# New order of every engine's steps in an attention stage and an expert stage, with five row buffers in place of three

## What was changed

In both of the first two phases the lines of every engine's loop get a new order and in part new offsets. The steps themselves do the same work on the same data. The ring of buffers for weighed rows has five places instead of three; two new buffers of 128 x 1024 are made for it, and the waits before a buffer is written again go back five experts. The recurrence is not touched. Left out below: the new loops of VectorE and GpSimd in the attention phase and of ScalarE and GpSimd in the second, which are of the same kind.

```diff
@@ -366,21 +366,21 @@
                 for dy in range(2):
                     mm = pe.matmul(bank(0)[:, 0:D], ones[:, :], w["pew"][:, dy * D:dy * D + D], start=(dy == 0), stop=(dy == 1))
                 mm.then_inc(s["pe_summed"], 1)
-                for i in range(0, PAIR + 2):
-                    on(i - 2, spread_values, 1)
-                    on(i, turn_x)
-                    on(i - 2, spread_values, 0)
-                    on(i - 2, score)
-                    on(i, embed)
-                    on(i - 1, turn_hn)
-                    on(i - 2, turn_p)
-                    on(i - 1, reduce_rows)
-                    on(i - 2, average)
-                    on(i - 1, query)
-                    on(i - 2, turn_a)
-                    on(i - 1, turn_sr)
-                    on(i - 1, keys_and_values)
-                    on(i - 2, project)
+                for i in range(-2, PAIR + 1):
+                    on(i - 1, turn_p)
+                    on(i - 1, average)
+                    on(i, query)
+                    on(i - 1, turn_a)
+                    on(i, turn_sr)
+                    on(i, keys_and_values)
+                    on(i - 1, project)
+                    on(i, spread_values, 1)
+                    on(i + 2, turn_x)
+                    on(i, spread_values, 0)
+                    on(i, score)
+                    on(i + 2, embed)
+                    on(i + 1, turn_hn)
+                    on(i + 1, reduce_rows)
 
...
@@ -488,21 +488,21 @@
                     act.activation(aT[:, :], both_banks(4), ACT.Copy).then_inc(s["aT_kept"], 1)
 
                 load_table(act, "exp")
-                for i in range(-2, PAIR + 2):
-                    on(i - 2, exponent)
-                    on(i - 1, norm_n)
-                    on(i, square_h)
-                    on(i - 1, keep_hn)
-                    on(i - 2, keep_p)
-                    on(i + 1, guess_x)
-                    on(i - 2, keep_a)
-                    on(i - 1, keep_q)
-                    on(i - 1, keep_sr)
-                    on(i - 2, keep_aT)
-                    on(i - 1, keep_keys_and_values)
-                    on(i - 1, spread_keys)
-                    on(i + 1, keep_x)
-                    on(i + 2, square_x)
+                for i in range(2, PAIR + 6):
+                    on(i - 5, keep_q)
+                    on(i - 5, keep_sr)
+                    on(i - 6, keep_aT)
+                    on(i - 5, keep_keys_and_values)
+                    on(i - 5, spread_keys)
+                    on(i - 3, keep_x)
+                    on(i - 4, norm_n)
+                    on(i - 3, square_h)
+                    on(i - 2, square_x)
+                    on(i - 5, exponent)
+                    on(i - 4, keep_hn)
+                    on(i - 2, guess_x)
+                    on(i - 5, keep_p)
+                    on(i - 5, keep_a)
 
...
@@ -790,7 +792,7 @@
         dist, select32 = sb("dist", PPT * P), sb("select32", E * P)
         scale2, tap_sum, tap_inv = sb("scale2", 1), sb("tap_sum", 1), sb("tap_inv", 1)
         mT, xb = hn, res
-        ring, rows2 = (mid[:, 0:N2], mid[:, N2:2 * N2], sqe[:, :]), (hnT[:, :], xe[:, :])
+        ring, rows2 = (mid[:, 0:N2], mid[:, N2:2 * N2], sqe[:, :], sb("ring3", N2)[:, :], sb("ring4", N2)[:, :]), (hnT[:, :], xe[:, :])
         lift = sb("lift", W)
         sqb, x2, xr, sqr, scratch, scratch2 = sb("sqb", N2), sb("x2", N2), sb("xr", N2), sb("sqr", N2), sb("scratch", W), sb("scratch2", W)
         small = {n: {k: sb(n + "_" + k, G2) for k in ("s1", "mean", "s2", "nv", "ln", "guess", "a", "b", "rstd")} for n in "br"}
@@ -939,7 +941,7 @@
                     for t in range(T):
                         for j in range(PPT):
                             r = slice(32 * j, 32 * j + 32)
-                            src = ring[(E * p + e) % 3][r, :].rearrange("p (l t n) -> p l t n", l=2, t=T)[:, :, t, :]
+                            src = ring[(E * p + e) % RING][r, :].rearrange("p (l t n) -> p l t n", l=2, t=T)[:, :, t, :]
                             mm = pe.matmul(bank(j)[32 * t:32 * t + 32, 0:256], w["mix"][r, e * C:e * C + C], src,
                                            start=(e == 0), stop=(e == E - 1), skip_group_check=True)
                     mm.then_inc(s["shared"], 1)
...
@@ -1011,48 +1013,48 @@
                 pe.wait_ge(s["dist_clamped"], 1)
                 pe.matmul(bank(7)[:, 0:288], w["block"][:, :], w["mix"][:, :], start=True, stop=True).then_inc(s["mix_summed"], 1)
                 for i in range(-7, PAIR + 7):
-                    on(i + 5, up, 6)
-                    on(i + 5, down, 2)
-                    on(i + 5, down, 3)
-                    on(i - 5, share, 4)
-                    on(i + 5, up, 7)
-                    on(i - 5, gate, 7)
-                    on(i - 5, share, 5)
-                    on(i + 2, turn_parts)
-                    on(i + 5, down, 4)
-                    on(i - 5, share, 6)
-                    on(i + 6, turn_u, 1)
-                    on(i - 4, gate, 0)
-                    on(i + 5, down, 5)
-                    on(i - 5, share, 7)
-                    on(i - 4, gate, 1)
-                    on(i + 5, down, 6)
-                    on(i - 5, turn_m)
-                    on(i + 5, down, 7)
-                    on(i + 6, up, 0)
-                    on(i + 6, up, 1)
-                    on(i - 6, blur_rows)
-                    on(i + 6, up, 2)
-                    on(i - 4, gate, 2)
+                    on(i + 4, route)
                     on(i - 7, turn_r)
+                    on(i - 4, gate, 3)
+                    on(i + 7, turn_u, 0)
+                    on(i + 6, down, 5)
                     on(i - 4, share, 0)
-                    on(i - 4, gate, 3)
+                    on(i + 6, up, 7)
+                    on(i + 6, down, 6)
+                    on(i - 4, gate, 4)
+                    on(i + 7, up, 0)
+                    on(i + 7, up, 1)
+                    on(i + 7, up, 2)
                     on(i - 4, share, 1)
+                    on(i - 4, gate, 5)
+                    on(i + 3, turn_parts)
                     on(i - 6, turn_x2)
-                    on(i + 4, turn_e)
-                    on(i + 6, up, 3)
-                    on(i - 4, gate, 4)
-                    on(i + 6, down, 0)
+                    on(i - 4, gate, 6)
+                    on(i + 6, down, 7)
                     on(i - 4, share, 2)
-                    on(i + 4, route)
                     on(i - 4, share, 3)
-                    on(i + 7, turn_u, 0)
-                    on(i - 4, gate, 5)
-                    on(i + 6, up, 4)
-                    on(i + 6, up, 5)
+                    on(i - 4, gate, 7)
+                    on(i + 7, down, 0)
+                    on(i + 7, up, 3)
+                    on(i + 7, turn_u, 1)
                     on(i - 7, project)
-                    on(i + 6, down, 1)
-                    on(i - 4, gate, 6)
+                    on(i - 4, share, 4)
+                    on(i - 4, share, 5)
+                    on(i + 7, up, 4)
+                    on(i - 3, gate, 0)
+                    on(i - 4, share, 6)
+                    on(i + 7, up, 5)
+                    on(i + 5, turn_e)
+                    on(i - 4, share, 7)
+                    on(i - 3, gate, 1)
+                    on(i + 7, down, 1)
+                    on(i + 7, down, 2)
+                    on(i - 4, turn_m)
+                    on(i + 7, down, 3)
+                    on(i + 7, up, 6)
+                    on(i - 3, gate, 2)
+                    on(i - 5, blur_rows)
+                    on(i + 7, down, 4)
 
...
@@ -1247,11 +1249,11 @@
 
                 def weigh_lifted(p, e):
                     pool.wait_ge(s["lifted"], before(p, e)[0])
-                    if E * p + e >= 3:
-                        pool.wait_ge(s["shared"], E * p + e - 2)
+                    if E * p + e >= RING:
+                        pool.wait_ge(s["shared"], E * p + e - RING + 1)
                     if p == 0 and e == 2:
                         pool.wait_ge(s["e_sqsummed"], PAIR)
-                    pool.tensor_tensor(half(ring[(E * p + e) % 3], 1), lift[:, :], XA[:, p * N2 + W:p * N2 + 2 * W], ALU.mult)\
+                    pool.tensor_tensor(half(ring[(E * p + e) % RING], 1), lift[:, :], XA[:, p * N2 + W:p * N2 + 2 * W], ALU.mult)\
                         .then_inc(s["lift_weighed"], 1)
 
                 def center_b(p):
...
@@ -1423,11 +1425,11 @@
                         dve.wait_ge(s["down_done"], STEPS)
                     if p == 0 and e == 2:
                         dve.wait_ge(s["e_sqsummed"], PAIR)
-                    if E * p + e >= 3:
-                        dve.wait_ge(s["shared"], E * p + e - 2)
+                    if E * p + e >= RING:
+                        dve.wait_ge(s["shared"], E * p + e - RING + 1)
                     for l in range(1 if e in LIFTED else 2):
                         dve.wait_ge(s[f"spread{l}"], E * p + e + 1)
```

(132 more changed lines are left out.)

## What the kernel has to compute

```python
x = x + attention_block(ln_channels(x))        # 2x2/2 patch conv to 16 tokens of 128, LayerNorm, LayerNorm,
                                               # q from all 16, k and v from a 2x2/2 conv (4 keys), LayerNorm there,
                                               # 8 heads of 16, softmax, projection, residual,
                                               # LayerNorm, 128 -> 512 gelu -> 128, residual
t = to_tokens(x)                               # 32768 tokens of 32
probs = softmax(ln(t) @ router_w + router_b)   # 8 experts, the best 2, weights normed to sum 1
t = t + sum_k p_k * (ln(t) @ expert_w[k] + expert_b[k])
x = from_tokens(t)
x = x + blur5x5(ln_channels(x))
t = to_tokens(x)
wx = batchnorm(ln(t) @ W.T) * gamma + beta     # mean and variance over all tokens
y = 0
for step in range(64):                         # a recurrence over the 64 pixels
    y = sigmoid(wx[step] + y @ V.T); t[step] += y
```

## Baseline

| | |
|---|---|
| median of 3 runs | 674.22 us (673.04 to 674.79) |
| the profiled execution | 673.97 us, span 672.2 us, mean granted clock 0.913 |
| TensorE matmul | 557.1 us busy (83%) |
| VectorE | 480.5 us (71%) |
| ScalarE | 371.1 us (55%) |
| GpSimd | 319.0 us (47%) |
| weigh, L1430, into the first two buffers | 64 + 4 instructions, 44.4 us, 684 ns each |
| gate, L926 | 128 matmuls of 128x512, 44.8 us |
| share, L943, from the first two buffers | 1376 small matmuls, 34.8 us |
| weigh_lifted, L1254, the same | 18 instructions, 22.9 us, 1270 ns each |

### Profiler output for the unedited kernel

How to read it: one execution, slowest core, us unless ns; L and a number is a source line. 1 busy time by engine, 2 the same in 40 slices (tenths; PEclk the granted TensorE clock), 3 DMA queues, 4 the chain that set the end, 5 groups by cost and what they waited for, 6 DMA issues and landing times. The chain is left out here.

```text
span 672.2 us, 16371 instructions
## 1 busy us (share of the span) xinstructions
PE 557.1 (83%) x6417; PEld 402.5 (60%) x6417; DVE 480.5 (71%) x1221; ACT 371.1 (55%) x729; POOL 319.0 (47%) x310
## 2 busy tenths in 40 slices
PE   1478989999979539999999954878999997659997
PEld 1367878877867427778677743224555444326886
DVE  3558888998773347789988887678999997403443
ACT  2367677867845147667567422224655555543554
POOL 4446755765552036656765642345677665410000
PEclk9788999999998669999999985789999999768998
DMA  6500000000000010000000000000000000000112
GB/s 219 198 1 1 3 1 2 2 1 2 2 1 2 1 47 1 1 1 1 1 2 1 1 0 0 3 3 2 3 2 3 3 3 2 1 0 32 63 64 95
DMA packets 2813, 13.04 MB, mean 19 GB/s; under 512 B 304, under 2 KB 560, under 8 KB 2352
## 3 DMA queue, kind: packets, MB, share of 16 engines
q1 hardware_dynamic: 2736, 11.99, 4.8%
HBM read 7.80 MB, written 4.19 MB: 18 GB/s over the span
## 5 line engine op out<-in xcount | busy, mean ns | idle before, releaser
L875 PEld LDWEIGHTS banks<-pack,f_mid 128*128 128x128 f32 x512 | 62.4, 192 | 12.9 <-issue 12.7
L875 PE MATMUL banks<-pack,f_mid 128*128 128x128 f32 x512 | 63.7, 275 | 0.0
L864 PE MATMUL banks<-f_hnT,pack 128*128 128x512 f32 x128 | 62.8, 606 | 0.0
L1065 ACT ACTIVATE f_mid<-banks,pack 128x512 f32<-128x512 f32 x64 | 42.8, 688 | 30.8 <-PE banks L864 19.3
L926 PE MATMUL banks<-f_pT,select 128*128 128x512 bf16 x128 | 44.8, 409 | 11.7 <-DVE f_mid L1430 9.9
L1430 DVE TENSOR_TENSOR f_mid<-banks,XA 128x512 f32<-128x512 f32 x68 | 44.4, 684 | 9.0 <-PE banks L926 8.9
L1640 DVE TENSOR_TENSOR H<-XA,Y 128x128 f32<-128x128 f32 x64 | 23.9, 373 | 37.5 <-ACT Y L1607 37.5
L1607 ACT ACTIVATE Y<-banks,r_bias 128x64 f32<-128x64 f32 x128 | 33.4, 311 | 26.8 <-PE banks L1590 26.1
L407 ACT ACTIVATE a_xm<-banks 64x512 f32<-64x512 f32 x32 | 36.3, 1136 | 18.3 <-PE banks L238 17.7
L1590 PEld LDWEIGHTS banks<-Y,pack 128*128 128x128 f32 x256 | 33.9, 192 | 11.0 <-ACT Y L1607 10.3
L1582 PE MATMUL banks<-XN3T,r_wxsT 128*128 128x128 f32 (+1 forms) x124 | 40.2, 414 | 0.0
(11 more groups left out here) (244 smaller groups left out, 1462.5 us busy)
## 6 DMA issues: line engine op xcount, KB each, us to landing
out<-H SPq DMA_DIRECT2D x7, 512.0 KB, 2.6
XA<-in_x SPq DMA_DIRECT2D x1, 2048.0 KB, 7.2
pack<-in_pack SPq DMA_DIRECT2D x1, 1483.0 KB, 5.7
XA<-in_x SPq DMA_DIRECT2D x2, 512.0 KB, 5.3
XA<-in_x SPq DMA_DIRECT2D x1, 1024.0 KB, 4.9
pack<-in_pack SPq DMA_DIRECT2D x1, 626.0 KB, 4.8
pack<-in_pack SPq DMA_DIRECT2D x1, 579.0 KB, 3.6
f_select<-in_select SPq DMA_DIRECT2D x1, 512.0 KB, 3.5
```

The source lines that it names most:

```text
L864: pe.matmul(bank(1 + g % 3), w["w1"][:, k * P:k * P + P], half(hnT, q % 2), start=True, stop=True)\
L875: mm = pe.matmul(bank(4 + q % 2)[:, t * D:t * D + D], mid[:, at:at + P], w["w2"][:, k * D:k * D + D], start=(k == 0 and t == 0), stop=(k = ...
L1065: act.activation(mid[:, (g % 4) * W:(g % 4) * W + W], bank(1 + g % 3), ACT.Gelu, bias=w["b1"][:, k:k + 1]).then_inc(s["gelu_done"], 1)
```

## Timing with the edit

The kernel now needs 3.7% more time.

The changed kernel takes 697.49 us (696.75 to 701.16, 4 runs), the kernel before 673.63 us beside it: a ratio of 1.037, 95% interval 1.032 to 1.042. The span of the profiled execution goes from 672.2 to 694.9 us. 667 us was forecast, with a range of 656 to 678 us. Ratios here leave out disturbed runs, so one can differ from the quotient of two medians.

A forecast was written before the change was run, and what follows sets the result against it. No single engine is full in two stages, so order could win only the 5 to 9% of waits there, nothing in feed-forward. 674.2 - 3 (attention) - 4 (experts) = 667 us, range 656 to 678.

The forecast's parts named there:

- the feed-forward part: Late feed-forward stretch: TensorE busy all of 30 us, matmuls all still issued, so the new order wins nothing there.
- Attention was forecast 3 us faster: Full attention, 150 us: up to 7 us from the normalised rows' wait, counted as 3 us because the exponent delays turn_p.
- The first half of the step: Attention: norm_n and square_h ahead of the exponent act on TensorE's 4.7 us wait in 100, worth up to 7 us.
- The second half: Attention: the exponent behind four ScalarE steps delays turn_p, VectorE has only 2.2 us of 25 free; 3 us counted.
- this move: Attention: TensorE's cycle stays the same but for reduce_rows, now ahead of turn_p; no size given.
- The five buffers: Experts: gates run up to four experts ahead instead of two, VectorE no longer waits for an ended share; 4 us gained.
- the ping-pong: Experts: gates still use one bank per half, so the alternation of gate and weigh stays; no size of its own.
- half of VectorE's free time: Experts: VectorE's free 1.9 to 2.5 us per 30 us bound the gain at some 9 us over 120; 4 us counted.
- The way to slower: Both parts: a VectorE or ScalarE step too early costs about 1 us in 8 pairs each, 682 us; slower 0.21.

## Review

### Why the prediction was wrong

**The main cause: two steps in the feed-forward part of the second phase.** The prediction gave the feed-forward part neither gain nor loss, since TensorE was busy 30 us of 30 there and its matmuls stay the same. That was the step that failed. Full use in one order says that no wait lies open in that order, not that none can be opened. The new order opened two. The transposes of the second half of a pair of tiles (turn_u 1) stood directly ahead of the matmul that needs ScalarE's copy of them (up 4): 0.87 us in each of the 8 pairs, 8.0 us in all with one wait at the start. And ScalarE had its copy of the turned expert weights (keep_parts) behind gelu 4, so that the transposes of the router's input (turn_e) waited 2.2 us for it in three pairs, 6.7 us. From the first up to the last down 140.1 us became 160.2. With turn_u 1 moved up past three feed-forward steps alone the stretch took 149.1 us, with keep_parts moved directly behind gelu 3 alone 150.2 us, and with both 139.9 us, with VectorE's and GpSimd's new order still in place. The kernel with both took 677.4 us instead of 697.5, so the places of these two lines are 20 of the 24 us.

**Part of that price is the clock.** Behind the 2.2 us waits of two of the three pairs the granted clock fell to 0.50, that is 1.2 of 2.4 GHz, and 24 down matmuls took 4.47 and 4.35 us instead of 2.84 us, some 3 us in both. With keep_parts moved the clock stayed at 1.00 there. The prediction had no term for it. The Trainium skill, in "TensorE: Matmul & The Clock Gate", section "What's actually happening", has the same two speeds and lets the busyness of TensorE choose; in this trace the fall follows the wait in two pairs of the three. The stretch had 7.2 us more of busy time in all; what the rest of it is was not traced.

**Attention was forecast 3 us faster and became about 4 us slower.** With the whole attention order put back, on top of the two moves, the kernel went from 677.4 to 673.3 us, the medians of 10 runs each. The traces before and after the change are 6 us apart there, but the new attention differs as much from trace to trace. The first half of the step held: TensorE's wait for the normalised rows, 4.7 us from 75 to 175 us, vanished. The second half, a small loss from the exponent behind other ScalarE steps, was sized too low. The exponent starts 3.26 us after its scores instead of at once, and the softmax weights 2.6 us later than before. reduce_rows, moved ahead of the transposes of these weights (turn_p), waits 7.3 us in the same stretch for rows that ScalarE has not copied yet. The prediction noted this move and gave it no price. It also left nothing between turn_p and average, which needs ScalarE's copy of what turn_p turned: 0.7 us in each pair, 2.9 us in the same stretch, the same fault as in the feed-forward part. TensorE's waits there are 12.8 us instead of 8.0, and a pair takes 24.08 us instead of 23.27 us. With reduce_rows alone put back behind turn_p both waits all but vanished and yet the kernel took 729.9 us, with 28.2 us of wait for the softmax weights and a clock of 0.83 from 75 to 175 us: the move is what covers the late softmax. That ScalarE's steps ahead of the exponent make it late is read from the traces; no run moved the exponent alone, and which of ScalarE's and VectorE's steps in attention delays most was not tried.

**The five buffers were forecast to win 4 us and won nothing that can be shown.** The wait that was to shrink, the gate's for the rows weighed by VectorE, was 11.4 us before and 11.4 us after. The gate writes one PSUM bank per half and can't write it again until VectorE has read it; a deeper ring of weighed rows doesn't touch that wait, as the prediction said of the ping-pong, and yet counted half of VectorE's free time as a gain. Between the last down and the recurrence the changed kernel's trace is 3.6 us shorter than the one before (208.4 against 212.0 us), but the kernel with all five buffers, the new order of that part, the two lines moved and the old attention took 213.1 us there, and 673.3 us in all against 674.0 us, interval 0.996 to 1.001. No run had the five buffers alone.

**The way to slower had the right mechanism and the wrong place and size.** It named one step set too early that holds all behind it, 1 us in each of 8 pairs of both parts, and 682 us. That sum does not fit its own terms: 1 us in 8 pairs of two parts is 16 us, which gives 690 us. The measured 697.5 us came from such holds, but the dearest ones were 2.2 us long, in the part that the prediction had set aside.

### What to carry to other kernels

An order of steps has to be priced stage by stage: for each step on the busiest engine, look at what stands between it and the step of another engine that it needs, in every part of the loop's run, also where half of the loop's lines do nothing because their pairs have not begun. Here two shares and a projection stand in the loop between the transposes and the up that needs them; in the feed-forward stretch all three were empty. A stage in which the busiest engine never waits has little to win from a new order, and here it lost 20 us.

Where a step waits with no plausible releaser in the profile, compare its start with the ends of all that its code waits for: here the ScalarE copy ended 0.10 us before, while the profile named nothing, or another engine.

### What the runs showed of the hardware that was not expected

A wait of 2.23 us on TensorE was followed by a granted clock of 0.50 in two pairs and by 1.00 in the one between them, all in the same trace and ahead of the same matmuls. The 24 downs (L877) behind the three waits:

```profile
341.39 4.47 PE L877 MATMUL banks<-pack,f_mid 128*128 128x128 f32 x24
...
364.58 2.84 PE L877 MATMUL banks<-pack,f_mid 128*128 128x128 f32 x24
```

```profile
386.26 4.35 PE L877 MATMUL banks<-pack,f_mid 128*128 128x128 f32 x24
```

The granted clock is 1.00 from 363.6 to 367.4 us, behind the second wait, and 0.50 from 386 to 388 us, behind the third; it is back at 1.00 from 390 us. Why the second pair kept its clock stays open.

The new attention phase itself did not run alike each time. Five kernels with the same attention code:

| kernel | clock, 60 to 75 us | last projection, us |
|---|---|---|
| the changed kernel | 1.00 | 244.0 |
| second phase in its old order | 0.77 | 250.3 |
| turn_u 1 moved | 0.75 | 249.8 |
| keep_parts moved | 1.00 | 241.6 |
| both moved | 0.77 | 248.5 |

The two traces of the old attention order have 1.00 there and end at 237.1 and 235.2 us. So single traces of the new attention phase can be compared only to within some 9 us. The times spread too: 676.0 to 686.1 us in four runs of the kernel with the old second phase, against 671.0 to 673.6 us in seven of the kernel before beside it; later the kernel before itself spread over 670.9 to 678.6 us in 19 runs.
